# Causal attention: sums transposed into the free columns of the row banks, four banks used without gaps, and a reordered head

## The edit

The turned sums of steps 0 to 9 no longer take a bank of their own: they are written into columns 384 to 511 of the two row banks of the step six later, and VectorE reads them there right behind the maximum, freeing the pair after that. No bank is passed over any more; a pair that wraps is read by two instructions. Two of the four key tiles of the first pair of sequences are copied out by ScalarE in place of VectorE. In the head of the list the projection ("qk") of the second pair moves behind the first stack, and some steps change places.

```diff
--- before.py
+++ after.py
@@ -110,13 +110,11 @@
 
-            assert uses.number[second] == uses.number[first] + 1 and uses.number[first] % 4 < 3
+            assert uses.number[second] == uses.number[first] + 1
             b = uses.first + uses.number[first] % 4
-            return ps[:, b * 512:(b + 2) * 512].rearrange("p (g n) -> p g n", g=2)
-
-        def pair_count(uses, first):
-
-            return 3 if ("over", uses.number[first] - 1) in uses.number else 2
+            if uses.number[first] % 4 < 3:
+                return [(ps[:, b * 512:(b + 2) * 512].rearrange("p (g n) -> p g n", g=2), slice(0, 2))]
+            return [(pbank(uses, key).unsqueeze(1), slice(k, k + 1)) for k, key in enumerate((first, second))]
 
@@ -378,13 +376,13 @@
         LAG = 3
-        AORDER = [("scores", 0, 0), ("rows4", 1, 0), ("scores", 0, 1), ("turn4", 1, 0), ("scores", 1, 0), ("corr_vo", 0, 0), ("scores", 1, 1)]
-        AORDER += [("scores", 2, 0), ("qk", 1, 0), ("stack", 0, 0), ("scores", 2, 1), ("corr_vo", 1, 0)]
+        AORDER = [("scores", 0, 0), ("scores", 0, 1), ("rows4", 1, 0), ("scores", 1, 0), ("turn4", 1, 0), ("scores", 1, 1), ("corr_vo", 0, 0)]
+        AORDER += [("scores", 2, 0), ("stack", 0, 0), ("corr_vo", 1, 0), ("scores", 2, 1), ("qk", 1, 0)]
         for n in range(4 * B + 5):
...
                 AORDER.append(("pv", (n - 2) // 4, (n - 2) % 4))
-            if 0 <= n - 3 < 4 * B:
+            if 4 * B - 2 * LAG <= n - 3 < 4 * B:
                 AORDER.append(("back", (n - 3) // 4, (n - 3) % 4))
@@ -418,6 +416,15 @@
 
+        def turned_beside(n, gp):
+
+            return ((n - 2 * LAG) // 4, (n - 2 * LAG) % 4) if gp == 0 and 2 * LAG <= n < 4 * B else None
+
+        def sums_key(b, i):
+
+            n = 4 * b + i + 2 * LAG
+            return ("row", *rows_of(n, 0)[1]) if n < 4 * B else ("aback", b, i)
+
         def columns_of(n, gp):
@@ -454,12 +461,6 @@
                 return pbank(for_vec, key)
-
-            def pair_banks(bank, uses, keys):
-
-                if keys and len(uses.number) % 4 == 3:
-                    uses.add(("over", len(uses.number)))
-                return [bank(key) for key in keys]
 
@@ -738,8 +739,8 @@
                 pe.wait_ge(*((rest_ready, k + 1) if p else (first_rest, k + 1)))
-                by_vec = (p, k) == (0, 1)
                 for j in range(4):
+                    by_vec = (p, k) == (0, 1) and j < 2
                     t = vec_bank(("st", p, k, j)) if by_vec else act_bank(("st", p, k, j))
@@ -762,6 +763,12 @@
 
+            def turn_sums(b, i, halves):
+                act_has(("apv", b, i))
+                for qt in range(2):
+                    last = pe.transpose(halves[qt], oc1[:, (4 * b + i) % 2, qt * P:(qt + 1) * P], ident)
+                return last
+
             for kind, b, i in LORDER:
@@ -771,13 +778,15 @@
                         act_has(("st", 0, 0, b))
-                        vec_has(("st", 0, 1, b))
+                        (vec_has if b < 2 else act_has)(("st", 0, 1, b))
                     elif first and b == 8 and i == 0:
...
                         act_has(("st2", second[0][0], second[0][1] // 2))
-                    rows = pair_banks(vec_bank, for_vec, [("row", *key) for key in first])
-                    cols = pair_banks(act_bank, for_act, [("col", *key) for key in second])
+                    rows = [vec_bank(("row", *key)) for key in first]
+                    cols = [act_bank(("col", *key)) for key in second]
+                    if first and turned_beside(b, i):
+                        turn_sums(*turned_beside(b, i), [t[:, 3 * P:4 * P] for t in rows])
                     for banks, keys, step, name in ((rows, first, 2, "mask_row"), (cols, second, 1, "mask_col")):
@@ -795,11 +804,11 @@
                         pe.matmul(t[:, 0:P], qst[r, 0, j, at:at + P], kst[r, j, at:at + P], start=False, stop=True,
-                                  skip_group_check=True).then_inc(vec_full, pair_count(for_vec, ("row", bb, j, g)) - 1 if g % 2 == 0 else 1)
+                                  skip_group_check=True).then_inc(vec_full, 1)
                     for t, (bb, j, g) in zip(cols, second):
...
                         pe.matmul(t[:, 0:P], kst[r, j, at + P:at + S], qst[r, 1, j, at + P:at + S], start=False, stop=True,
-                                  skip_group_check=True).then_inc(act_full, pair_count(for_act, ("col", bb, j, g)) - 1 if g % 2 == 0 else 1)
+                                  skip_group_check=True).then_inc(act_full, 1)
                 elif kind == "stack":
@@ -826,13 +835,10 @@
                 elif kind == "back":
-                    act_has(("apv", b, i))
                     t = vec_bank(("aback", b, i))
-                    for qt in range(2):
-                        last = pe.transpose(t[:, qt * P:(qt + 1) * P], oc1[:, n % 2, qt * P:(qt + 1) * P], ident)
-                    last.then_inc(vec_full, 1)
+                    turn_sums(b, i, [t[:, 0:P], t[:, S:S + P]]).then_inc(vec_full, 1)
                 elif kind == "turn":
-                    vec_has(("aback", b, 3))
+                    vec_has(sums_key(b, 3))
                     t = act_bank(("oT1", b))
@@ -1013,7 +1019,7 @@
             def spread(p, k):
-                for j in range(4):
+                for j in range(2 if (p, k) == (0, 1) else 0, 4):
                     key = ("st", p, k, j)
@@ -1124,6 +1130,7 @@
             spread(0, 0)
+            spread(0, 1)
             used = []
@@ -1134,12 +1141,13 @@
                     full(second)
-                    g = first[3]
-                    act.activation(pT1[:, (b - LAG) % 3, g:g + 2, :], two_banks(for_act, first, second)[:, :, 0:3 * P], ACT.Exp, scale=1.0 / 11.3125)\
-                       .then_inc(act_free, pair_count(for_act, first))
+                    for scores, of in two_banks(for_act, first, second):
+                        g = first[3] + of.start
+                        act.activation(pT1[:, (b - LAG) % 3, g:g + of.stop - of.start, :], scores[:, :, 0:3 * P], ACT.Exp, scale=1.0 / 11.3125)\
+                           .then_inc(act_free, of.stop - of.start)
                 elif kind == "pv":
                     if n >= 2:
-                        vec_bank_full(("aback", (n - 2) // 4, (n - 2) % 4))
+                        vec_bank_full(sums_key((n - 2) // 4, (n - 2) % 4))
                     copy_out(("apv", b, i), oc1[:, n % 2, :], pbank(for_act, ("apv", b, i), 256))
@@ -1477,9 +1485,20 @@
             var(4, 3, x)
-            for j in range(4):
+            for j in range(2):
                 full(("st", 0, 1, j))
                 vec.tensor_scalar(kst[:, j, 0:512], pbank(for_vec, ("st", 0, 1, j)), K["sixteen"], None, ALU.add).then_inc(vec_free, 1)
+            def shares(b, i, keys, at):
+
+                places = two_banks(for_vec, *keys) if len(keys) == 2 else [(pbank(for_vec, keys[0]).rearrange("p (q n) -> p q n", q=2), slice(0, 2))]
+                for sums, of in places:
+                    t = sums[:, :, at:at + P].rearrange("p q (j n) -> p q j n", j=4)
+                    d = rec1[:, b, of, 4 * i:4 * i + 4].unsqueeze(3)
+                    after(vec.reciprocal(d, t[:, :, :, AD:AD + 1]))
+                    o = or1[:, b % 2, of, 32 * i:32 * i + 32].rearrange("p q (g d) -> p q g d", g=4)
+                    last = vec.tensor_tensor(o, t[:, :, :, 0:AD], d.broadcast_to([P, of.stop - of.start, 4, AD]), ALU.mult)
+                    last.then_inc(vec_free, of.stop - of.start if len(keys) == 2 else 1)
+
             vec.wait_ge(mneg_zero, 1)
@@ -1489,25 +1508,26 @@
                     full(second)
-                    gp, (_, b, i, g), banks = i, first, pair_count(for_vec, first)
-                    scores = two_banks(for_vec, first, second)[:, :, 0:3 * P].rearrange("p g (m k) -> p g m k", m=3)
-                    vec.tensor_reduce(mx[:, b % 2, i, g:g + 2, :], scores, AX.X, ALU.max).then_inc(vec_free, banks)
+                    turned = turned_beside(b, i)
+                    gp, (_, b, i, g) = i, first
+                    for scores, of in two_banks(for_vec, first, second):
+                        heads, count = slice(g + of.start, g + of.stop), of.stop - of.start
+                        last = vec.tensor_reduce(mx[:, b % 2, i, heads, :], scores[:, :, 0:3 * P].rearrange("p g (m k) -> p g m k", m=3), AX.X, ALU.max)
+                        if not turned:
+                            last.then_inc(vec_free, count)
+                    if turned:
+                        shares(*turned, (first, second), 3 * P)
                     if i % 2 == 1 and gp == 1:
                         own(second)
+                        if b >= 2:
+                            vec.wait_ge(act_full, for_act.number[("st2", b - 2, i // 2)] + 1)
                         part = mx[:, b % 2, i - 1:i + 1]
                         after(vec.tensor_tensor(part[:, :, :, 1], part[:, :, :, 1], part[:, :, :, 2], ALU.max))
-                        if b >= 2:
```

(10 more changed lines are left out.)

## The computation

```python
def _L1_attn_ref(x, qw, kw, vw, ow):            # x: 4 x 256 x 128, n_heads 16, n_dim 8
    Q = rope((x @ qw).reshape(batch, seq, n_heads, n_dim), freq)      # and K; V without rope
    score = Q @ jnp.swapaxes(K, -1, -2) / jnp.sqrt(jnp.float16(dim))
    mask = jnp.tril(jnp.ones((1, 1, seq, seq), dtype=jnp.float32))
    score = score - 10000000000.0 * (1.0 - mask)
    weights = jax.nn.softmax(score, axis=-1)
    attn = weights @ V
    merged = jnp.transpose(attn, (0, 2, 1, 3)).reshape(batch, seq, dim)
    return merged @ ow
...
x = x + _L1_attn_ref(_layernorm(x, axis=-1), ...)
```

## Where the time went without the edit

| | |
|---|---|
| median of 3 runs | 431.84 us (428.33 to 432.22) |
| profiled execution, its own time | 432.98 us |
| its span | 431.2 us |
| PE, DVE, ACT, POOL busy | 85%, 59%, 51%, 22% |
| mean granted TensorE clock | 0.949 |
| chain that ended last, by engine | PE 65%, DVE 17%, ACT 9%, issue 4%, POOL 3%, DMA 2% |

### Profiler output for the unedited kernel

The page is one execution under the profiler, slowest core; times in us unless marked ns, Lnnn a source line. Parts: engine busy times, 40 slices in busy tenths (PEclk is TensorE's granted clock), DMA queues, the critical chain, the costliest instruction groups (busy, mean ns, idle before and its releaser), DMA issues.

```text
span 431.2 us, 8341 instructions
## 1 busy us (share of the span) xinstructions
PE 367.0 (85%) x3250; PEld 225.3 (52%) x3250; DVE 255.2 (59%) x657; ACT 220.7 (51%) x405; POOL 93.6 (22%) x147
## 2 busy tenths in 40 slices
PE   0886966989998999899989798887878789699997
PEld 0643533647555655655666544544545465346637
DVE  2788766397666635633543585836764654778452
ACT  1497453695766596576517431575565324154120
POOL 3300056403726533070101120200200020010000
PEclk9999778999999999999999996998999978899999
DMA  8300000000002100000013000000000000000000
GB/s 286 137 1 2 0 0 2 1 0 2 2 2 83 70 2 2 2 2 2 2 21 146 0 2 1 2 3 2 3 2 5 0 2 0 0 2 0 26 0 24
DMA packets 4789, 8.99 MB, mean 21 GB/s; under 512 B 400, under 2 KB 3600, under 8 KB 4368
## 3 DMA queue, kind: packets, MB, share of 16 engines
q1 hardware_dynamic: 4752, 8.48, 5.7%
HBM read 7.95 MB, written 0.52 MB: 20 GB/s over the span
## 4 chain that ended last, share of the span: by engine, by line
PE 65%; DVE 17%; ACT 9%; issue 4%; POOL 3%; DMA 2%; SPq 0%; DVEq 0%; ACTq 0%
PE ps L524 5%; PE ps L650 5%; PE ps L499 4%; PE ps L911 4%; PE ps L931 4%; PE ps L662 3%; PE ps L913 3%; DVE regA L1494 3%; PE ps L568 3%; PE ps L487 2%; PE ps L729 2%; DMA cx<-in_ctx 2%; PE ps L673 2%; PE ps L786 2%; ACT regB L1084 2%
## 5 line engine op out<-in xcount | busy, mean ns | idle before, releaser
L1084 ACT ACTIVATE regA<-ps,shift,rnk 128x256 f32<-128x256 f32 x80 | 38.2, 575 | 9.4 <-PE ps L650 9.4
L1635 POOL TENSOR_TENSOR rnk<-ssq,half 128x8 f32<-128x8 f32 x24 | 40.7, 1697 | 2.0
L1494 DVE TENSOR_REDUCE regA<-ps 128x6 f32<-128x768 f32 x32 | 30.3, 954 | 18.0 <-PE ps L797 17.9
L1138 ACT ACTIVATE regA<-ps 128x768 f32<-128x768 f32 x32 | 25.7, 809 | 20.2 <-PE ps L801 20.0
L1620 POOL TENSOR_SCALAR rtmp<-mv 128x2 f32<-128x2 f32 x24 | 6.1, 253 | 135.0 <-DVE mv L1214 134.8
L1182 ACT ACTIVATE regA<-ps 128x512 f32<-128x512 f32 x18 | 10.7, 597 | 37.8 <-PE ps L911 37.8
L962 ACT ACTIVATE regA<-ps 128x256 f32<-128x256 f32 (+2 forms) x44 | 20.9, 503 | 17.6 <-PE ps L826 9.3
L1084 ACT ACTIVATE regB<-ps,shift,rnk 128x256 f32<-128x256 f32 x48 | 23.3, 576 | 2.9 <-PE ps L650 2.8
L477 PE MATMUL ps<-w_k,urow 128*128 128x128 f32 x40 | 8.4, 323 | 14.9 <-DVE urow L1220 14.7
L1595 DVE TENSOR_TENSOR regA<-regA,ps 128x512 f32<-128x512 f32 x18 | 12.4, 687 | 14.7 <-PE ps L913 12.9
L911 PE MATMUL ps<-uT,regB 128*128 128x512 f32 x36 | 21.0, 667 | 0.0
(11 more groups left out here) (296 smaller groups left out, 907.2 us busy)
## 6 DMA issues: line engine op xcount, KB each, us to landing
regB<-in_e SPq DMA_DIRECT2D x1, 1736.0 KB, 6.8
w_x<-in_xw SPq DMA_DIRECT2D x1, 1219.0 KB, 11.3
w_k<-in_k SPq DMA_DIRECT2D x1, 1157.0 KB, 6.7
regA<-in_h SPq DMA_DIRECT2D x1, 544.0 KB, 6.0
w_m<-in_m SPq DMA_DIRECT2D x1, 530.0 KB, 7.5
w_f<-in_f SPq DMA_DIRECT2D x1, 514.5 KB, 9.1
x<-in_x SPq DMA_DIRECT2D x1, 512.0 KB, 4.4
cx<-in_ctx SPq DMA_DIRECT2D x1, 512.0 KB, 8.8
```

The lines of the kernel that those rows point to most:

```text
L1084: last = act.activation(pT[n % XH][:, 2 * v + kt, :], scores[:, kt, :], ACT.Exp, bias=shift[:, 1:2], scale=rnk[:, v, 2 * b + kt, n % XH:n ...
L1138: act.activation(pT1[:, (b - LAG) % 3, g:g + 2, :], two_banks(for_act, first, second)[:, :, 0:3 * P], ACT.Exp, scale=1.0 / 11.3125)\
L1494: vec.tensor_reduce(mx[:, b % 2, i, g:g + 2, :], scores, AX.X, ALU.max).then_inc(vec_free, banks)
L1635: pool.tensor_tensor(rnk[:, s, tile, :], ssq[:, s, tile, :], half[:, 0:XH], ALU.pow).then_inc(rnk_ready, 1)
```

## On the chip

Change in run time: -1.3%.

| | before | after |
|---|---|---|
| median | 432.21 us (20 runs, 428.33 to 437.19) | 426.44 us (20 runs, 423.77 to 429.92) |
| ratio, 95% interval | | 0.9866 (0.9836 to 0.9897) |
| span of the profiled execution | 431.2 us | 424.8 us |
| mean granted TensorE clock | 0.949 | 0.956 |

A forecast was written before the change was run, and what follows sets the result against it. The prediction took causal attention to be bound by TensorE and VectorE alternating, with TensorE waiting for the reduce. Loop 5 plus head 1.5 less costs 0.5 gave 6 us, 431.8 to 425.8 us, range 420.5 to 431.

The forecast's parts named there:

- The loop: Causal attention, about 257 to 351 us: reduce, masks, score matmul, reduce, joined by refills; 5 us of TensorE's 6.1 us waits gained.
- The step that failed: Row banks: the sums' bank between two row pairs shifts the next onto a bank being reduced, so nothing is filled ahead.
- the 0.5 us of costs: Attention: row pairs held some 0.5 us longer for the shares, and wrapped pairs read by two instructions; together about 0.5 us lost.
- The head: Second pair's qk matmuls, 3.75 us at clock 0.50, moved behind the first stack, with ScalarE's exponentials started earlier: 1.5 us gained.
- Work that follows in order should shift with it: Work behind the attention on the same engines, out to the tail, should move earlier with the gain, 6 us in sum.
- The rival way: Attention: longer holds, split reads, ScalarE key copies add 0.3 us per 16 steps; column-bank waits, slower head clock; 436 us, chance 0.10.

## Looking back

### Why the prediction was right, and for which wrong reason

The prediction was 425.8 us, 6 us less than before; measured were 426.4 us, 5.8 us less (ratio 0.9866, 0.9836 to 0.9897). The main cause of the gain is that the rings are used without passing a bank over, above all the ring of row banks that VectorE empties. A kernel with the new head, the sums in a bank of their own and no gaps took 424.4 us; with the passing-over put back in the row ring alone 431.3 us, in the column ring alone 427.7 us. The other part of the gain is the reordered head: alone it took the kernel from 433.0 to 430.0 us (ratio 0.994), and the ring change without it from 433.0 to 429.5 us (ratio 0.994).

The loop was read rightly. The prediction said that each refill waited for the reduce just before it. The trace of before has four reduces in a row, each followed 0.10 to 0.22 us after its end by the next mask matmuls, and from the second reduce of step 8 to that of step 10 it is 7.3 us; after the change it is 6.4 us. TensorE's wait for a row pair to be reduced went from 5.2 us to 1.8 us (0.9 us at the masks and 0.9 us at the turned sums, which are now written into the pair first).

The step that failed is the cause: the prediction put the wait down to the bank of the turned sums that stood between two row pairs. With the sums back in a bank of their own, and the rings without gaps, the kernel took 424.4 us, no slower than the changed kernel (426.0 and 426.4 us). The count of the row ring fits this. Once the sums flow, with a bank passed over in each step, a step used six bank numbers: two pairs, the sums, a gap. A gap is only released together with the pair behind it, since the semaphore counts in order. Then all four pairs of two steps need a number that the pair just before them releases, and nothing is filled ahead. Without the gap a step uses five, and only the first pair of a step needs its predecessor. In the free columns it uses four, and no pair needs it, but for those behind the few other users of the ring. Over the whole attention 20 of the 32 row pairs needed the pair just before them in the kernel before, 12 with the sums in their own bank and no gaps, 4 in the changed kernel. But there each first pair is held for the shares too, 0.20 and 0.23 us of work behind the reduce. What the last step down brings, the longer hold seems to take: the stage of the steps was 45.3 us with free columns and 44.0 us without, at full clock in both. The intervals of the two kernels' ratios overlap, so a cost of the free columns is likely but not shown.

With the sums in the free columns but banks passed over in both rings, the kernel was back at the time of before (ratio 0.999, 0.995 to 1.003). The count would not lead one to expect this, as that row ring passes over two banks only and 7 pairs need their predecessor. The trace shows 3.8 us of waits for the shares at the two pairs behind those gaps, and 3.5 us of waits for the exponentials at the masks, against 1.1 us. And what the gaps in the column ring cost, 3.3 us by themselves, has no cause shown: the same count there is 21 pairs of 32 with them and 19 without.

The Trainium skill, "PSUM — Partial Sum Buffer", section "PSUM bank collisions raise a hardware error", says that two engines may not touch one bank on the same partitions at once, even in different columns; so free columns are not free storage, since they are released only with their bank. The waits put here keep the engines apart, and no run tested the rule.

The terms of the sum. The loop was taken as 5 us. The stage shrank by 5.1 us, but 2.1 us of that came with the head alone, whose steps, with the old rings, took 48.3 us at full clock against 50.4. Of these, at most 1.7 us is the 3.4 us at half clock that the kernel before had in the steps (half of it, an estimate). The rings and the columns are worth 3.0 us there (48.3 to 45.3), while the prediction had 4.5 us, 5 less the 0.5 us of costs: too large by 1.5 us. It was sized by TensorE's waits for the reduce, and a part of these stayed (1.8 us) or came back as waits for the exponentials: 2.1 us at the products with the values, where there had been 1.0, and 1.1 us at the masks, where there had been 0.4. Splitting the wrapped pairs cost little: two reduces of 384 elements took 1.02 us, one of 768 took 0.96 us.

The head was taken as 1.5 us. With the head alone changed its stage shrank by 1.5 us, as said, and the kernel by 2.5 us by the ratio. In the changed kernel the stage shrank by 3.0 us. The size follows the clock: the granted clock was 0.50 for 10.2 us of the head before, for 6.8 us with the head alone, and for 3.4 us in the changed kernel. The variant with the sums in their own bank, whose head is the same code as the changed kernel's, had 6.8 us at half clock and a head of 27.4 us, 1.5 us longer. So the second 1.5 us is where a slow stretch fell, and no part of the plan.

"Work that follows in order should shift with it" was wrong by 2.5 us. Behind the steps, where nothing was changed, the changed kernel took 107.1 us instead of 104.6. TensorE's granted clock fell from 1.00 to 0.50 at about 319 us, after 1.8 us in which it was idle at the turned rows, and stayed there until 326 us; in the kernel before it was idle for 1.5 us there and the clock stayed at 1.00 until 343 us. The same transforms took 2.49 instead of 1.94 us. The Trainium skill, "TensorE: Matmul & The Clock Gate", section "Part 1: The HAM clock gate (the "warmup" mystery)", has TensorE at one of two levels, 1.2 or 2.4 GHz, after how busy it has been; the trace agrees in the levels (0.50 and 1.00) and in that the fall comes behind idle time. Idle time of this length alone does not bring the fall. In the variants with the sums in their own bank, without gaps or with gaps in one ring, TensorE was idle there for 1.50 us, as before, and the clock fell at this place too; with the head alone changed it was idle for 1.50 us and the clock stayed full. In all, it fell there in the profiles of all five kernels with at least one ring without gaps (in both profiles of the changed kernel), and in neither of the two with both rings as before and an undisturbed clock there. So the loss went with the new rings; by which mechanism was not tested.

So the total was right because errors met, which is luck. In the spans, the change measured 3.0 us in the rings, 2.1 us in the steps that came with the head alone and the slow stretch no longer there, 3.0 us at the head and 0.8 us ahead of it (same code, less time at half clock), less 2.5 us behind: 6.4 us, where the prediction had 4.5 and 1.5. The rival way, to 436 us by the longer hold of the row pairs and the split reads, did not come about in the changed kernel. A form of it did when banks were passed over as well: there TensorE waited twice 1.9 us for the shares to leave a row pair, and the kernel was no faster than before.

### What to carry to other kernels

When buffers are used as a ring and freed by a counter in order, count for each filling which earlier use it has to wait for, gaps included: a skipped slot takes a number like a used one, and here was released later, only with the pair behind it. Such a count says where to look, not what it costs: it gave no reason for the 3.3 us of the gaps in the column ring, and marked the two pairs behind gaps in the row ring, but not that each would wait 1.9 us. Reading a pair that wraps by two instructions (here 1.02 us instead of 0.96) was much cheaper than passing a slot over. Before a result is moved into the spare columns of a buffer, try it with only the gaps gone: the hold of the shared buffer may take what the slot brings.

### What the runs showed of the hardware

Where a slow stretch of TensorE's clock falls changes with small shifts in the schedule, and can move the time of a stage by 1.5 to 3 us without a change in its work (the head with the same code, 27.4 and 25.9 us; the part behind the steps, 104.6 and 107.1 us). Between 250 and 352 us the time at half clock hardly moved, 20.5 us before and 19.1 us after. But before, 10.2 us of it lay in the head, 3.4 us in the steps and 6.8 us behind them; after, 3.4 us in the head, none in the steps and the rest behind. Over the whole span it was 44.4 us before and 37.5 us after. Two kernels are better compared stage by stage, with the granted clock of each stage beside its time, or by runs of equal mean clock, than by one profile's span each.
